# Offset stage with a third slot of outputs and its codes on VectorE; sampling with its folds two together

## The diff under test

The offset stage gets three slots of outputs instead of two; `at` and `rounded` lose their second buffer. The int8 codes move from GpSimd to VectorE, ahead of `part3`. Six constants (`w_all`, `ident`, `b_col`, `conv_band`, `conv_halo`, `conv_bias`) leave the loads made in the offset stage and are loaded at pair 4 of the sampling stage. The folds of the sampling stage stand two together, after every fourth tile, with 16 `picked` buffers instead of 8; the product of a pair follows tile 2 instead of tile 1.

```diff
-        SLOTS, IN_SLOTS = 2, 2
+        SLOTS, IN_SLOTS = 3, 2
...
-        across_dist, pick_dist, at, rounded, apart, rest = ([sb(f"{n}{s}", [FULL, COLS]) for s in range(2)] for n in (
-            "across_dist", "pick_dist", "at", "rounded", "apart", "rest"))
+        across_dist, pick_dist, apart, rest = ([sb(f"{n}{s}", [FULL, COLS]) for s in range(2)] for n in (
+            "across_dist", "pick_dist", "apart", "rest"))
+        at, rounded = sb("at", [FULL, COLS]), sb("rounded", [FULL, COLS])
...
+            def code(n):
+                dve.wait_ge(odd_done, n + 1)
+                dve.tensor_scalar(codes[slot(n)][:, :, cols(n)], out[slot(n)][:, PICKS_AT:SIGN_AT, cols(n)], -BEYOND, BEYOND,
+                                  ALU.max, ALU.min).then_inc(codes_done, 1)
...
                 if n >= 2:
+                    code(n - 2)
                     part3(n - 2)
...
-            def code(n):
-                pool.wait_ge(odd_done, n + 1)
-                pool.tensor_scalar(codes[slot(n)][:, :, cols(n)], out[slot(n)][:, PICKS_AT:SIGN_AT, cols(n)], -BEYOND, BEYOND,
-                                   ALU.max, ALU.min).then_inc(codes_done, 1)
...
-        PRODUCT_AT = 1
+        PRODUCT_AT = 2
+        TOGETHER = 2
+        PICKED_RING = 2 * TOGETHER * GROUP
...
             def body(q, slot, before, after, unit):
+                if q == LATE_PAIR:
+                    load(ready.late_loads(ins), late_loaded)
...
+            def fold_steps(q, n):
+                for g in range(n * TOGETHER, (n + 1) * TOGETHER):
+                    fold_step(q, g)
...
-                    if tile == PRODUCT_AT and before:
-                        fold_step(q - 1, FOLD_GROUPS - 1)
-                    if tile not in (EDGE, CENTRE) and tile % 2 and tile > 1:
-                        fold_step(q, tile // 2 - 1)
+                    if tile in (EDGE, CENTRE) or tile % (2 * TOGETHER) != 1:
+                        continue
+                    if tile > 1:
+                        fold_steps(q, tile // (2 * TOGETHER) - 1)
+                    elif before:
+                        fold_steps(q - 1, FOLD_GROUPS // TOGETHER - 1)
...
-                    since(dve, fold_done, q * FOLD_GROUPS + tile // 2 - 1)
+                    since(dve, fold_done, q * FOLD_GROUPS + tile // 2 + 1 - 2 * TOGETHER)
```

More of the change, by code:

```diff
@@ L1306, in whole_pairs @@
                 act.wait_ge(at_done, n + 1)
-                since(act, even_done, n - 1)
-                act.activation(rounded[n % 2][:], at[n % 2][:], ACT.Identity, bias=whole[:, 0:1], scale=0.5
+                since(act, even_done, n)
+                act.activation(rounded[:], at[:], ACT.Identity, bias=whole[:, 0:1], scale=0.5
                                ).then_inc(rounded_done, 1)
@@ L1375, in even @@
                 dve.wait_ge(rounded_done, n + 1)
-                dve.tensor_scalar(out[slot(n)][:, PICKS_AT, cols(n)], rounded[n % 2][:], -WHOLE, None, ALU.add
+                dve.tensor_scalar(out[slot(n)][:, PICKS_AT, cols(n)], rounded[:], -WHOLE, None, ALU.add
                                   ).then_inc(even_done, 1)
@@ L1382, in place @@
                     dve.wait_ge(first_dist_done, g + 1)
+                since(dve, apart_done, n)
                 per = ROWS_OF_UNIT
                 lines = base[:, u * per:(u + 1) * per].unsqueeze(2).broadcast_to([FULL, per, SIDE])
-                dve.scalar_tensor_tensor(at[s][:].rearrange("p (g w) -> p g w", w=SIDE),
+                dve.scalar_tensor_tensor(at[:].rearrange("p (g w) -> p g w", w=SIDE),
                                          pick_dist[s][:].rearrange("p (g w) -> p g w", w=SIDE), -0.5 * SIDE, lines,
@@ L1393, in beside @@
                 since(dve, share_done, n - 1)
-                dve.scalar_tensor_tensor(apart[s][:], out[slot(n)][:, PICKS_AT, cols(n)], -2.0, at[s][:], ALU.mult, ALU.add
+                dve.scalar_tensor_tensor(apart[s][:], out[slot(n)][:, PICKS_AT, cols(n)], -2.0, at[:], ALU.mult, ALU.add
                                          ).then_inc(apart_done, 1)
@@ L1450, in part2 @@
                 pool.tensor_scalar(out[slot(n)][:, 1, cols(n)], rest[n % 2][:], 0.0, None, ALU.add).then_inc(part2_done, 1)
-            def code(n):
-                pool.wait_ge(odd_done, n + 1)
-                pool.tensor_scalar(codes[slot(n)][:, :, cols(n)], out[slot(n)][:, PICKS_AT:SIGN_AT, cols(n)], -BEYOND, BEYOND,
-                                   ALU.max, ALU.min).then_inc(codes_done, 1)
-            for n in range(TOTAL + 2):
-                if 1 <= n <= TOTAL:
+            for n in range(TOTAL + 1):
+                if n:
                     part2(n - 1)
-                if n > 1:
-                    code(n - 2)
                 if n < TOTAL and n % UNITS == 0:
@@ L1602, in loads, with late_loads @@
             (self.fold[:], ins["fold_cols"]), (self.fold_edge[:], ins["edge_fold"]), (self.centre_w[:], ins["centre_cols"]),
-            (self.gather[:], ins["gather_rows"]), (self.column[:], ins["pick_column"]), (self.kind[:], ins["kind_column"]),
+            (self.gather[:], ins["gather_rows"]), (self.column[:], ins["pick_column"]), (self.kind[:], ins["kind_column"])]
+    def late_loads(self, ins):
+        return [
             (self.w_all[:], ins["W_ws"].partition_broadcast(128)),
@@ L1610, with sample_and_weigh @@
 PICK_SCALE = -1.0 / ONE
-def sample_and_weigh(nc, own, own_images, at, samples, ready):
+def sample_and_weigh(nc, own, own_images, at, samples, ready, ins):
     with ExitStack() as ctx:
@@ L1657, in sample_and_weigh @@
         near = [sb(f"near{s}", [FULL, SPANS, COLS]) for s in range(NEAR_RING)]
-        picked = [sb(f"picked{s}", [FULL, COLS]) for s in range(2 * GROUP)]
+        picked = [sb(f"picked{s}", [FULL, COLS]) for s in range(PICKED_RING)]
         columns = [sb(f"columns{s}", [FULL, SIDE]) for s in range(2)]
@@ L1688, in sample_and_weigh @@
         x_loaded = [sem(f"x_loaded{s}") for s in range(2)]
+        late_loaded = sem("late_loaded")
+        LATE_PAIR = 4
         terms_done, sums_done, y_done = sem("terms_done"), sem("sums_done"), sem("y_done")
@@ L1765, in body @@
                     since(sp, y_done, coming - 1)
+                    sp.wait_ge(late_loaded, len(ready.late_loads(ins)) * 16)
                     samples_written(IN_C)
@@ L1873, in fold_step @@
                     last = pe.matmul(value_ps[r * QUARTER:(r + 1) * QUARTER, :], fold[:, g, :],
-                                     picked[(GROUP * g + r) % (2 * GROUP)][:], start=g == 0, stop=g == FOLD_GROUPS - 1)
+                                     picked[(GROUP * g + r) % PICKED_RING][:], start=g == 0, stop=g == FOLD_GROUPS - 1)
                 last.then_inc(fold_done, 1)
+            def fold_steps(q, n):
+                for g in range(n * TOGETHER, (n + 1) * TOGETHER):
+                    fold_step(q, g)
             def join_step(q, line):
@@ L1897, in _ @@
             pairs(pe, body)
-            fold_step(PAIRS - 1, FOLD_GROUPS - 1)
+            fold_steps(PAIRS - 1, FOLD_GROUPS // TOGETHER - 1)
             since(pe, picked_done, (PAIRS * STEPS - LINES + 1) * PAIR)
@@ L1975, in pick_step @@
                     dve.scalar_tensor_tensor(
-                        picked[(PAIR * tile + i) % (2 * GROUP)][:].rearrange("p (r x) -> p r x", r=PHASES),
+                        picked[(PAIR * tile + i) % PICKED_RING][:].rearrange("p (r x) -> p r x", r=PHASES),
                         picks[m // LOADED][:, i, m % LOADED, :].rearrange("p (r x) -> p r x", r=PHASES)[:, :, j * n:(j + 1) * n], column[:, 0:1],
@@ L2351, in program @@
                       ready, ins)
-        sample_and_weigh(nc, own, own_images, at, samples, ready)
+        sample_and_weigh(nc, own, own_images, at, samples, ready, ins)
         finish_images(nc, own, samples, ready, out, out_stored)
```

## The computation

```python
off = conv3x3(x, W_ref) + b_ref                  # (B, H, W, C, M=4, 2)
offs = concatenate([off, zeros, 2.0 - off], axis=-2)
coords = offs + base                             # base: linspace(0, 1) in y and x
samp = grid_sample_zeros(x, coords[..., 0], coords[..., 1])
out = einsum('bhwck,ck->bhwc', samp, W_ws) + b_ws
return out.transpose(0, 3, 1, 2) + x
```

## Baseline

| what | value |
|---|---|
| median of 3 runs | 2980.41 us (2978.24 to 2990.12) |
| time of the profiled execution | 2966.83 us |
| its span | 2965.1 us (cores 2950.6 to 2965.1) |
| busy share of the span, PE / DVE / ACT / POOL | 86% / 54% / 32% / 30% |
| offset matmuls, first to last start | 1564.2 to 1742.4 us |
| last groups of the offset stage: ScalarE starts on groups 2 and 7 | 1605.89 and 1765.79 us |
| last store of shares issued, first load of the sampling stage issued | 1794.72, 1802.97 us |
| 1700 to 1750 us: PE busy, granted clock, DMA share, GB/s | 24.00 of 50 us, 0.77, 0.66, 138 |
| 2100 to 2400 us (sampling): PE busy, DVE busy, granted clock, DMA share | 295.53, 221.94 of 300 us, 1.00, 0.33 |

### One profiled run, no edit

The page is one execution under the profiler, slowest core; times in us unless marked ns, Lnnn a source line. Parts: engine busy times, 40 slices in busy tenths (PEclk is TensorE's granted clock), DMA queues, the critical chain, the costliest instruction groups (busy, mean ns, idle before and its releaser), DMA issues. The chain is left out here.

```text
span 2965.1 us, 40791 instructions; the slowest of 8 cores (2950.6 to 2965.1 us)
## 1 busy us (share of the span) xinstructions
PE 2549.1 (86%) x15312; PEld 1182.2 (40%) x15312; DVE 1608.6 (54%) x2565; ACT 953.5 (32%) x1864; POOL 882.3 (30%) x857
## 2 busy tenths in 40 slices
PE   3699999996997999678764436999999999999989
PEld 2588888884784444233321101222222222222222
DVE  7356555664550100354545245777777777777752
ACT  6322222222121332000002124555555555555520
POOL 3211111110200000000005345555555555565541
PEclk9999999997998999898987767999999999999999
DMA  3011111111636999798856752323333333333321
GB/s 115 27 36 36 36 36 36 36 65 58 207 123 167 289 286 286 238 271 263 263 167 166 144 137 83 94 84 94 87 93 84 100 103 93 101 103 101 93 74 48
DMA packets 197162, 365.05 MB, mean 123 GB/s; under 512 B 42324, under 2 KB 133992, under 8 KB 190056
## 3 DMA queue, kind: packets, MB, share of 16 engines
q1 hardware_dynamic: 148488, 194.22, 23.4%
q10 hardware_dynamic: 41312, 145.97, 16.8%
q0 software_dynamic: 7168, 22.26, 2.3%
HBM read 304.48 MB, written 53.69 MB: 121 GB/s over the span
## 5 line engine op out<-in xcount | busy, mean ns | idle before, releaser
L1975 DVE SCALAR_TENSOR_TENSOR smp_picked<-ready_picks,ready_column,smp_line 128x512 f32<-128x512 int8 x1024 | 705.5, 744 | 220.9 <-PE smp_line L1863 220.9
L1924 ACT ACTIVATE smp_away<-smp_t 128x512 int32<-128x512 f32 x1024 | 556.2, 595 | 432.4 <-PE smp_t L1824 432.4
L2043 POOL TENSOR_SCALAR smp_near<-smp_away 128x1024 f32<-128x1024 int32 (+1 forms) x544 | 548.6, 1009 | 451.8 <-ACT smp_away L1924 418.6
L1863 PE MATMUL smp_line<-smp_near,smp_columns 64*64 64x512 f32 x4096 | 557.7, 615 | 6.8 <-DVE smp_picked L1975 5.9
L294 PE MATMUL att_proj<-feats_coarse,att_w_coarse 128*128 128x512 f32 x768 | 305.8, 398 | 17.9 <-POOL att_w_fine L480 17.9
L296 PE MATMUL att_proj<-feats_fine,att_w_coarse 128*128 128x512 f32 x768 | 299.9, 391 | 0.0
L295 PE MATMUL att_proj<-feats_coarse,att_w_fine 128*128 128x512 f32 x768 | 299.4, 390 | 0.0
L1873 PE MATMUL smp_value_ps<-smp_picked,ready_fold 128*32 128x512 f32 x2048 | 272.7, 605 | 1.0 <-DVE smp_picked L1975 1.0
L1824 PE MATMUL smp_t<-ready_coords,ready_spread 64*128 64x512 bf16 x1024 | 200.9, 389 | 62.1 <-PEq L37 60.1
L1824 PEld LDWEIGHTS smp_t<-ready_coords,ready_spread 64*128 64x128 bf16 x1024 | 49.1, 92 | 482.2 <-ACT smp_away L1924 357.4
L881 PE MATMUL win_v_ps<-win_slots,win_x_t 128*128 128x512 f32 x512 | 228.0, 599 | 3.3 <-ACT win_x_t L921 3.1
(11 more groups left out here) (219 smaller groups left out, 2827.0 us busy)
## 6 DMA issues: line engine op xcount, KB each, us to landing
win_slots<-in_Wv_w_dram SPq DMA_DIRECT2D x64, 1024.0 KB
ready_picks<-codes ACTq DMA_DIRECT2D x248, 256.0 KB, 3.7
exp_w<-in_Wout_w_dram ACTq DMA_DIRECT2D x16, 2048.0 KB
window_w<-in_Wout_w_dram ACTq DMA_DIRECT2D x14, 2048.0 KB
attended<-exp_y SPq DMA_DIRECT2D x16, 528.0 KB, 15.1
off_x_in<-attended SPq DMA_DIRECT2D x8, 1056.0 KB
ln_x<-in_tokens_dram SPq DMA_DIRECT2D x16, 512.0 KB
w_ring<-in_Wqk_p_dram SPq DMA_DIRECT2D x16, 512.0 KB
```

Of the source, the lines that this page charges most:

```text
L1863: last = pe.matmul(lines[i][half * SIDE:(half + 1) * SIDE, :], columns[slot][d, :], by[d, half, :], start=True, stop=True)
L1924: act.activation(to[:, half, :], t[:], ACT.Abs, scale=ONE).then_inc(away_done, 1)
L1975: dve.scalar_tensor_tensor(picked[(PAIR * tile + i) % (2 * GROUP)][:].rearrange("p (r x) -> p r x", r=PHASES), picks[m // LOADED][:, i, m ...
L2043: pool.tensor_scalar(to, by, -1.0 / ONE, 1.0, ALU.mult, ALU.add).then_inc(near_done, 1)
```

## On the chip

New time over old: 0.9867, so faster.

The kernel after takes 2943.02 us (median of four runs, 2938.36 to 2947.97), the kernel before 2981.63 us (median of four, with one more run than before the prediction). The ratio is 0.9867, with a 95% interval of 0.9839 to 0.9894: 39 us less, faster beyond its interval. Executions in which the cores of a die ran longer at a lower granted clock are left out of every ratio here.

A forecast was written before the change was run, and what follows sets the result against it. The prediction took the offset stage to be bound by a ring of waits and sampling by TensorE. It summed 2980 - 45 (offset stage) - 5 (sampling) = 2930 us, with 2900 to 2955 us in 8 of 10 cases.

The forecast's parts named there:

- a ring of waits and not an engine: Offset stage: TensorE waits 116.5 us for input, ScalarE 110.4 us for stores of the group two back.
- 45 us less: Offset stage: the forecast sum, 50 us less between ScalarE's groups with 5 us possibly given back by the tail.
- With three slots ... most of the 110.4 us goes: Offset stage: a full group then lies between store and wait, removing most of ScalarE's 110.4 us wait for landed stores.
- about 1 us: Offset stage: estimated VectorE time for a unit's codes, against 3.7 us on GpSimd; said not to be the limit.
- About 22 us each, 50 us less: Offset stage: ScalarE's groups 2 to 7 were expected about 22 us apart instead of 32, 50 us less in all.
- TensorE's wait for input becomes the limit: Offset stage: input loads queue on SyncE behind stores needing the previous group's work, so not all 110.4 us is gained.
- About two thirds busy: Offset stage: how full the prediction took the DMA engines to be already before the change.
- The tail may give back 5 us: End of the offset stage: with more stores outstanding, the tail might take 5 us longer.
- Sampling 5 us shorter: Sampling, taken as TensorE-bound: 5 us left of the 13 us gained by putting two folds together.
- 13 us by an estimate of 0.1 us a turn: Sampling: two folds together save one turn between kinds of matmul, 0.1 us, 128 times.
- The price, put at 8 us: Sampling: with two line slots VectorE holds TensorE up now and then, so only 5 of 13 us were left as gain.
- The late constants: "a few us": Offset stage: loading the constants later was to free a few us of queue and traffic.

## Afterwards

### Why the prediction was right in its time and wrong in its parts

The forecast was 2930 us, 2900 to 2955; the kernel took 2943. The direction and the range held. That the total came this close is in part luck, as errors of opposite sign cancel inside the offset stage. The parts:

- **The bound of the offset stage, a ring of waits and not an engine: right.** The stage fell from 253.2 to 204.8 us (mean of the cores), with TensorE's busy time in it unchanged (91.9 and 90.6 us); 45 us less had been forecast and 48.4 were measured.
- **"With three slots ... most of the 110.4 us goes": the cause was read too narrowly, and this is the step that failed.** The profile put ScalarE's 110.4 us down to the last store that landed. But the gap began long before that store was issued. In one such gap of 18.7 us, ScalarE stood 8.6 us for the outputs of the group before, of which GpSimd's codes were the last, 3.4 us were issuing and only 6.7 us landing; over the five such gaps the shares are 43.5, 23.5 and 43.3 us, so a third slot could take 43 us and not most of 110. Three slots alone bring 27.0 us of stage (253.2 to 226.2), and leave 56.6 us in four gaps in which ScalarE stands at the next store in its own program order, waiting for the outputs and issuing.
- **Codes on VectorE "about 1 us", given nothing in the sum: the size right (1.07 us for 3.70), the worth wrong.** The prediction compared GpSimd's time with no limit and saw it off the path. On GpSimd, two units of 5.3 us and 2.2 us of edge work run in a row between the arrival of a group and the stores of the one before. Moving the codes alone shortens the stage by 33.6 us (253.2 to 219.6), the largest share of any single part: in every group it cuts 6 us (16.7 to 10.4) between ScalarE's start and its first store. Part of the price came back too, as VectorE's own instructions got 0.7 us a unit shorter once GpSimd no longer made the codes. Taking only that move out of the finished kernel costs 15.5 us, taking only the slot out 7.6. (Whole times do not show this order: with the codes moved alone the ratio is 0.9873, with the full change 0.9867.) **The main cause of the measured gain is that these two parts cut two pieces of one ring: with both, and the constants still early, the stage takes 207.2 us, 46.0 of the 48.4 us.** Their single gains, 33.6 and 27.0 us, overlap; they don't add up to it, because once one is in, arriving input bounds more of the groups: of groups 2 to 7 one waits for input before, two with either part alone, three with both (slowest core of each).
- **"About 22 us each, 50 us less": too much.** From the start of group 2 to that of group 7 it takes 127.8 us on the slowest core after, 25.6 for each group, so 32 us less. The forecast that TensorE's wait for input becomes the limit holds, but its size was missed: a gap of 26 us stayed ahead of group 3 and one of 36 us ahead of group 6, where the DMA engines are 93% busy. "About two thirds busy" was read from one stretch of the kernel before (0.66); the 50 us from 1677 us on, which overlap it by half, had 0.98.
- **"The tail may give back 5 us", meant as a loss: the wrong sign.** From ScalarE's start on the last group to the first load of sampling it was 37.2 us and is 29.5. The chain behind the last group runs through the same GpSimd work. With the start of the stage up to group 2, 7.2 us shorter and not in the forecast at all, the terms are 32.1 + 7.7 + 7.2 = 47.0 us on the slowest core of each kernel. The 45 us forecast were 50 less 5: that they lie so near is luck. The tail's size was not weighed for want of the same reading: which engine is last before a store.
- **Sampling 5 us shorter: wrong sign; it became 3.8 us longer.** The gain was sized well (13 us by an estimate of 0.1 us a turn; with the 0.13 us measured, 128 pairs of folds make 16.6). The price, put at 8 us, was 17.6 us: TensorE waits 10.3 us more for VectorE's picks and 7.3 us more for ScalarE's conversions. The prediction weighed 1.34 us of TensorE per tile against 1.37 us of VectorE's picks; it left out that VectorE also has a 0.68 us product in one of the four runs of tiles, and that the centre step now comes more tiles behind the last fold. That the new order causes it is shown: with single folds and the product behind tile 1 again, and all else of the change kept, sampling takes 1062.3 us on average, as before. How much of it is the folds' and how much the product's is not told apart.
- **The late constants: "a few us"** are within the scatter of the profiles (2.4 us in the stage, while equal code differed by 2.9).
- **Sum.** 48.4 less 3.8 and 0.3 makes 44.3 us by the stages, and 39 us by the times. In the profiled execution the untouched stages ahead ended 18.3 us later on average, and the spans of the slowest cores differ by 18.9 us only. The late cores are the six whose granted clock was 0.93 to 0.94 from 800 to 1200 us; the two at 0.97 came as early as before. Why these six is open.

### What to carry to other kernels

A wait put down to a store that lands is a chain, not a latency: take the start of the gap and the issue time of that store, and cut the gap into what produces the data, what issues the stores and what lands. In these runs only the last was bought by another buffer; the first was bought by moving the slowest producer, which may be an engine with a busy share of 30%. When two parts of a change cut the same ring, run each alone and take each out: here 33.6 and 27.0 us alone, 15.5 and 7.6 us when taken out. A wait put down to a matmul can be misread as well: where that matmul was done long before, look at what the waiting engine itself was issuing. Work bunched to save turns of TensorE has to be weighed against the slack that its even spread gave the other engines, run by run and with every extra instruction that falls into a run.

### What the runs showed of the hardware

- The same two-sided clamp of 128x1024 bf16 into int8 took 3703 ns on GpSimd and 1072 ns on VectorE, a ratio of 3.5. A conversion of 128x512 f32 into bf16 took 1720 ns on GpSimd.
- With the codes moved off GpSimd and nothing else changed, five VectorE instructions of 128x512 got shorter: 1064 to 728, 903 to 679, 773 to 698, 746 to 715 and 476 to 418 ns, 0.72 us for a unit.
- A turn less between matmul shapes gave 0.13 us: two folds from start to start in 1.85 us, one in 0.99.
- The same code ahead of the offset stage ended 1535.8 to 1549.1 us into the program in one execution, with a granted clock of 0.97 to 0.98 from 800 to 1200 us on every core. In another it ended at 1543.1 and 1547.0 us on the two cores at 0.97 and at 1555.9 to 1572.4 us on the six at 0.93 or 0.94; in a third at 1576.0 and 1576.5 us on the two cores at 0.90 and at 1532.6 to 1547.0 us on the six at 0.97 or 0.98. The stages themselves agree far better at equal code, within 1 us in sampling and 3 us in the offset stage.
